# Query norms computed as rows beside the key norms and turned on VectorE, with new queue orders

**Profiler page.** One profiled execution on the slowest core, in us unless ns is written; L12 is line 12 of the kernel. 1 busy time (PEld: TensorE's weight loads), 2 busy tenths in 40 slices (PEclk: granted clock), 3 DMA queues, 4 the chain that ended last, 5 costly groups with the idle time before them and its releaser, 6 DMA issues.

```text
span 414.2 us, 19013 instructions; the slowest of 8 cores (404.8 to 414.2 us)
## 1 busy us (share of the span) xinstructions
PE 361.2 (87%) x7897; PEld 295.7 (71%) x7897; DVE 276.8 (67%) x825; ACT 285.5 (69%) x906; POOL 210.5 (51%) x245
## 2 busy tenths in 40 slices
PE   6799997899969897989889986999898998697885
PEld 5567676778858786777768875888787897465564
DVE  1578716676747776676757665676666764899576
ACT  2188834788858887787788966888888864375451
POOL 1135617775755766484757575476556200267100
PEclk8699999999989999999999998999999999899999
DMA  6994015000061004300150005100000000000000
GB/s 135 318 335 164 2 33 172 7 3 3 3 207 54 3 3 157 106 3 5 37 201 25 6 3 206 54 5 3 5 5 3 4 2 2 1 2 0 2 2 13
DMA packets 10480, 23.74 MB, mean 57 GB/s; under 512 B 1086, under 2 KB 8476, under 8 KB 9628
## 3 DMA queue, kind: packets, MB, share of 16 engines
q1 hardware_dynamic: 10396, 22.54, 17.1%
HBM read 22.40 MB, written 0.13 MB: 54 GB/s over the span
## 4 chain that ended last, share of the span: by engine, by line
PE 59%; ACT 14%; DVE 12%; issue 9%; DMA 2%; POOL 2%; SPq 1%; DVEq 0%; ACTq 0%; POOLq 0%
PE PS L493 10%; PE PS L574 7%; ACT SH L723 6%; PE PS L587 4%; PE PS L548 4%; PE PS L528 3%; PE PS L1060 3%; PE PS L515 3%; PE PS L1088 3%; PE PS L612 3%; PE PS L625 3%; PE PS L531 2%; PE PS L1076 2%; PE PS L634 2%; DMA MAT<-in_mats 2%
## 5 line engine op out<-in xcount | busy, mean ns | idle before, releaser
L723 ACT ACTIVATE SH<-PS,nb,rq 128x64 f32<-128x64 f32 x192 | 75.1, 401 | 10.2 <-DVE nb L841 10.1
L984 POOL TENSOR_TENSOR qk<-t,rt 128x512 f32<-128x512 f32 x48 | 61.4, 1279 | 17.2 <-DVE t L814 15.8
L994 POOL TENSOR_TENSOR SH<-SH,rs 128x256 f32<-128x256 f32 x48 | 29.5, 614 | 76.1 <-DVE rs L850 75.9
L974 POOL TENSOR_TENSOR rt<-rt,LT 128x512 f32<-128x512 f32 x48 | 61.1, 1273 | 5.1 <-DVE rt L804 5.1
L493 PE MATMUL PS<-XS,WL 128*128 128x128 f32 x384 | 54.0, 284 | 2.7 <-DVE XS L917 1.1
L493 PEld LDWEIGHTS PS<-XS,WL 128*128 128x128 f32 x384 | 46.5, 191 | 7.4 <-DVE t L814 2.8
L574 PE MATMUL PS<-lpt,lv 32*64 32x64 f32 (+1 forms) x1728 | 36.6, 222 | 12.7 <-issue 9.4
L574 PEld LDWEIGHTS PS<-lpt,lv 32*64 32x64 f32 x1728 | 31.2, 134 | 19.9 <-issue 16.9
L685 ACT ACTIVATE sq<-PS 128x512 f32<-128x512 f32 x48 | 28.5, 593 | 15.9 <-DVE rt L804 15.9
L814 DVE TENSOR_TENSOR t<-PS,LT 128x512 f32<-128x512 f32 x48 | 32.6, 680 | 8.5 <-ACT sq L685 8.2
L723 ACT ACTIVATION_READ_ACCUMULATOR SH<-PS,nb,rq 128x1 f32 x192 | 38.3, 199 | 0.0
(11 more groups left out here) (200 smaller groups left out, 830.9 us busy)
## 6 DMA issues: line engine op xcount, KB each, us to landing
WL<-in_wl SPq DMA_DIRECT2D x6, 2048.0 KB, 9.5
WB<-in_w SPq DMA_DIRECT2D x8, 512.0 KB, 8.2
W<-in_f SPq DMA_DIRECT2D x6, 341.0 KB
WM<-in_wmod SPq DMA_DIRECT2D x2, 384.0 KB, 7.0
W<-in_f SPq DMA_DIRECT2D x6, 128.0 KB
TAB<-in_tabs SPq DMA_DIRECT2D x1, 512.0 KB, 8.1
WG<-in_wgu SPq DMA_DIRECT2D x2, 128.0 KB, 7.3
W<-in_f SPq DMA_DIRECT2D x6, 42.5 KB
```

The source lines that it names most:

```text
L723: x = e.activation(pe_[:, p, u * DH:(u + 1) * DH], PS[:, B_ITEM[n % 2], u * DH:(u + 1) * DH], ACT.Exp, bias=nb[:, p, u:u + 1], scale=rq[:, ...
L974: e.tensor_tensor(x, x, table, ALU.mult).then_inc(s_t2, 1)
L984: e.tensor_tensor(qk[:, :, 2 * g:2 * g + 2, WIN + j * HALF:WIN + (j + 1) * HALF], *(x[:, p, :].rearrange("p (i c n) -> p i c n", i=2, c=2) ...
L994: e.tensor_tensor(pn[:, p, 0:256].rearrange("p (g k) -> p g k", g=4), pe_[:, p, 0:256].rearrange("p (g k) -> p g k", g=4), rs[:, p, 0:4].u ...
```

**Timings so far.**

- three runs: 416.19, 419.04, 436.53 us, median 419.04
- the profiled execution: 416.44 us, its slowest core's span 414.2 us
- TensorE matmul busy: 361.2 us (87%)
- ScalarE busy: 285.5 us (69%)
- VectorE busy: 276.8 us (67%)
- GpSimd busy: 210.5 us (51%)
- chain that ended last, by engine: PE 59%, ACT 14%, DVE 12%, issue 9%

**Computes.**

```python
def l2norm(t):
    return t / jnp.maximum(jnp.linalg.norm(t, axis=-1, keepdims=True), 1e-12)
...
def attn_layer(x, Wqkv, qs, ksc, Wo):          # 16 heads of 64, n = 256 tokens
    q, k, v = jnp.split(x @ Wqkv, 3, -1)        # then split into heads
    q, k = l2norm(q) * qs, l2norm(k) * ksc
    q = q * cos * scale + rotate_half(q) * sin * scale
    k = k * cos * inv + rotate_half(k) * sin * inv
    out = local_attention(q, k, v)              # windows of 32, each sees itself and the one before, softmax of 8 q.k
    return out @ Wo
...
for i in range(6):
    x = attn_layer(shift_tokens(x), ...) + x
    x = ffn_layer(shift_tokens(x), ...) + x     # LayerNorm, W1, a * gelu(gate), W2
```

**Modification.** The sums of the squared queries no longer come from 16 matmuls of one column each. The four matmuls that sum the squared keys take the squared queries as well (256 columns in place of 128), so that both norms come as rows. ScalarE takes Ln and Exp of 256 columns in place of 132. VectorE then transposes the 32x32 blocks of the query rows into `tq` and picks one column of each, which gives the four columns that the softmax scales need. Buffers `kn`, `rl` and `tq` are laid out for it, and the row maxima are put where the norms were. Besides, the lists of all engines are reordered, in the local layers and in both blocks of full attention; in TensorE's local list the feed-forward's second matmul (`down`) now stands at the end of a round, and `hidden` before `gate`.

```diff
@@ -112,7 +112,8 @@
         t1, rt, sq = (sb(v, [P, 2, 4 * HALF]) for v in ("t1", "rt", "sq"))
         lpt = sb("lpt", [P, 2, 4 * DH])
         qk = sb("qk", [P, 2, PAIRS, WIN + S])
-        kn = sb("kn", [P, QUADS, WIN + S + 8])
+        kn = sb("kn", [P, QUADS, HALF + WIN + S])
+        tq = sb("tq", [P, 3, HALF])
         lv_ = sb("lv", [P, 2, 2, INNER])
         c2 = sb("c2", [P, HALF])
         rstd = sb("rstd", [P, HALF])
@@ -120,7 +121,7 @@
         hg = sb("hg", [P, 3, HALF])
         ga = sb("ga", [P, 3, HALF])
 
-        rl = sb("rl", [P, 2, HALF + 4])
+        rl = sb("rl", [P, 2, 2 * HALF])
         qkT = sb("qkT", [P, PAIRS, 2, S])
         vb = sb("vb", [P, PAIRS, 2, P])
         mx = sb("mx", [P, 2, 16])
@@ -201,6 +202,7 @@
         s_rn = sem("s_rn")
         s_pz = sem("s_pz")
         s_rq = sem("s_rq")
+        s_tq = sem("s_tq")
         s_tk = sem("s_tk")
         s_vev = sem("s_vev")
         s_sc = sem("s_sc")
@@ -443,9 +445,11 @@
             l, r = divmod(n, 2 * QUADS)
             return l, r // QUADS, r % QUADS
 
-        def norm_columns(n):
-
-            return (4 * DH + HALF, 4 * DH) if place(n)[1] else (4 * DH, 4 * DH + 4)
+        def queries_and_keys(n):
+
+            l, j, g = place(n)
+            x = kn[:, g, 0:HALF]
+            return bass.AP(x.tensor, x.offset, [x.ap[0], [HALF + WIN + j * HALF, 2], [1, HALF]])
 
         def windows(x):
 
@@ -467,7 +471,7 @@
 
         B_VALUES = B_V - 1, B_V
 
-        TOP = 4 * DH + HALF + 4
+        TOP = 4 * DH
 
         def local_pe(e):
 
@@ -518,18 +522,14 @@
 
             def norms(n):
 
-                p, (queries, keys) = n % 2, norm_columns(n)
+                p = n % 2
                 e.wait_ge(s_sq, n + 1)
                 if n >= 2:
                     e.wait_ge(s_exp, n - 1)
-                for u in range(4):
-                    for c, r, q in HEADS:
-                        a = c * HALF + u * WIN
-                        e.matmul(PS[q, B_ITEM[p], queries + u:queries + u + 1], sq[r, p, a:a + WIN],
-                                 ONES[r, r.start:r.start + 1], start=True, stop=True)
+                squared = sq[:, p, :].rearrange("p (i c n) -> p c i n", i=2, c=2)
                 for c, r, q in HEADS:
-                    i = e.matmul(PS[q, B_ITEM[p], keys:keys + HALF], ONES[r, r.start:r.start + WIN],
-                                 sq[r, p, (2 + c) * HALF:(3 + c) * HALF], start=True, stop=True)
+                    i = e.matmul(PS[q, B_ITEM[p], 4 * DH:4 * DH + 2 * HALF].rearrange("p (i n) -> p i n", i=2),
+                                 ONES[r, r.start:r.start + WIN], squared[r, c, :, :], start=True, stop=True)
                 i.then_inc(s_ssq, 1)
 
             def scores(n):
@@ -616,7 +616,9 @@
             def hidden(f):
 
                 l = f // 2
-
+                if f % 2 == 0:
+                    e.wait_ge(s_wf[l % 2], 48 * (l // 2 + 1))
+                e.wait_ge(f_h, f + 1)
                 e.wait_ge(s_vev, before["project_v"])
                 if before["values"]:
                     e.wait_ge(s_oev, before["values"])
@@ -664,14 +666,14 @@
                          WB[:, 2 * INNER + t * P:2 * INNER + (t + 1) * P], start=True, stop=True).then_inc(s_early, 1)
 
             rounds([
-                (down, 1, -2), (values, 4, -3), (project, 4, 0), (scores, 4, -1), (half_centre, 1, 0),
-                (project, 4, 1), (project_v, 4, 0), (project, 4, 2), (norms, 4, 0), (norms, 4, 1),
-                (half_variance, 1, 0), (values, 4, -2), (scores, 4, 0), (project_out, 4, -3), (early, 8, 0),
-                (values, 4, -1), (scores, 4, 1), (project_out, 4, -2), (project_out, 4, -1), (norms, 4, 2),
-                (early, 8, 1), (centre, 1, -1), (project, 4, 3), (early, 8, 2), (variance, 1, -1),
-                (early, 8, 3), (early, 8, 4), (project_v, 4, 2), (early, 8, 5), (scores, 4, 2),
-                (values, 4, 0), (gate, 1, -1), (hidden, 1, -1), (norms, 4, 3), (project_out, 4, 0),
-                (early, 8, 6), (early, 8, 7)],
+                (project, 4, 0), (scores, 4, -1), (project_v, 4, 0), (project, 4, 1), (project, 4, 2),
+                (norms, 4, 0), (half_variance, 1, 0), (values, 4, -2), (project_out, 4, -3), (early, 8, 0),
+                (norms, 4, 1), (early, 8, 1), (early, 8, 2), (scores, 4, 0), (values, 4, -1),
+                (scores, 4, 1), (project_out, 4, -2), (project_out, 4, -1), (early, 8, 3),
+                (project_v, 4, 2), (early, 8, 4), (norms, 4, 2), (centre, 1, -1), (project, 4, 3),
+                (early, 8, 5), (variance, 1, -1), (early, 8, 6), (values, 4, 0), (early, 8, 7),
+                (scores, 4, 2), (hidden, 1, -1), (gate, 1, -1), (norms, 4, 3), (project_out, 4, 0),
+                (down, 1, -1), (values, 4, 1), (half_centre, 1, 1)],
                 (half_centre, half_variance, early))
 
         def local_act(e):
@@ -697,19 +699,17 @@
 
             def norms(n):
 
-                (l, j, g), p, at = place(n), n % 2, min(norm_columns(n))
+                p = n % 2
                 e.wait_ge(s_ssq, n + 1)
-                e.activation(rl[:, p, :], PS[:, B_ITEM[p], at:at + HALF + 4], ACT.Ln, bias=KC[:, 0:1],
+                e.activation(rl[:, p, :], PS[:, B_ITEM[p], 4 * DH:4 * DH + 2 * HALF], ACT.Ln, bias=KC[:, 0:1],
                              scale=NSCALE).then_inc(s_ln, 1)
                 e.wait_ge(s_ln, n + 1)
                 if n >= 4:
 
                     e.wait_ge(s_tk, n - 3)
-                if n >= 8:
-                    e.wait_ge(s_rq, n - 7)
-                to = WIN + j * (HALF + 4) - 4
-                e.activation(kn[:, g, to:to + HALF + 4], rl[:, p, :], ACT.Exp, bias=KC[:, 1:2],
-                             scale=-0.5).then_inc(s_rn, 1)
+                    e.wait_ge(s_tq, n - 3)
+                e.activation(queries_and_keys(n), rl[:, p, :].rearrange("p (i n) -> p i n", i=2), ACT.Exp,
+                             bias=KC[:, 1:2], scale=-0.5).then_inc(s_rn, 1)
 
             def exps(n, h):
 
@@ -784,14 +784,14 @@
                 e.activation(vb[:, t, 0, :], PS[:, B_EARLY[t % 2], 2 * HALF:3 * HALF], ACT.Copy).then_inc(s_eev, 1)
 
             rounds([
-                (norms, 4, -1), (exps_high, 4, -2), (evac, 4, -3), (squares, 4, 0), (half_square, 1, 0),
-                (exps_low, 4, -1), (exps_high, 4, -1), (half_deviation, 1, 0), (squares, 4, 1),
-                (evac_v, 4, 0), (norms, 4, 0), (evac, 4, -2), (squares, 4, 2), (norms, 4, 1), (evac, 4, -1),
-                (exps_low, 4, 0), (exps_high, 4, 0), (evac_early, 8, -2), (evac_early, 8, -1),
-                (exps_low, 4, 1), (exps_high, 4, 1), (evac_early, 8, 0), (spread, 1, -1), (norms, 4, 2),
-                (evac_early, 8, 1), (evac_early, 8, 2), (deviation, 1, -1), (evac_early, 8, 3),
-                (squares, 4, 3), (evac_v, 4, 2), (gate_table, 1, -1), (evac, 4, 0), (evac_early, 8, 4),
-                (evac_early, 8, 5), (gates, 1, -1), (exps_low, 4, 2)],
+                (exps_low, 4, -2), (evac, 4, -3), (exps_high, 4, -2), (evac_early, 8, -1),
+                (half_square, 1, 0), (squares, 4, 0), (evac_v, 4, 0), (exps_low, 4, -1),
+                (half_deviation, 1, 0), (exps_high, 4, -1), (squares, 4, 1), (norms, 4, 0),
+                (evac_early, 8, 0), (evac, 4, -2), (evac_early, 8, 1), (norms, 4, 1), (evac_early, 8, 2),
+                (squares, 4, 2), (evac, 4, -1), (exps_low, 4, 0), (evac_early, 8, 3), (exps_high, 4, 0),
+                (exps_low, 4, 1), (evac_early, 8, 4), (exps_high, 4, 1), (evac_v, 4, 2), (spread, 1, -1),
+                (evac_early, 8, 5), (norms, 4, 2), (deviation, 1, -1), (evac, 4, 0), (evac_early, 8, 6),
+                (squares, 4, 3), (gate_table, 1, -1), (gates, 1, -1), (norms, 4, 3)],
                 (evac_early, half_square, half_deviation))
 
         def local_dve(e):
@@ -821,8 +821,13 @@
                 e.wait_ge(s_rn, n + 1)
                 if n >= 4:
                     e.wait_ge(s_exp, n - 3)
-                at = WIN + S if j else WIN - 8
-                e.tensor_reduce(rq[:, n % 4, :], kn[:, g, at:at + 8].rearrange("p (i u) -> p u i", i=2),
+                p = n % 2
+                if n >= 2:
+                    e.wait_ge(s_rq, n - 1)
+                e.transpose(tq[:, p, :], kn[:, g, 0:HALF]).then_inc(s_tq, 1)
+                e.wait_ge(s_tq, n + 1)
+                e.tensor_reduce(rq[:, n % 4, :],
+                                tq[:, p:3:2 - p, :].rearrange("p i (u k) -> p u i k", u=4)[:, :, :, 0],
                                 AX.X, ALU.min).then_inc(s_rq, 1)
 
             def maxima(n):
@@ -832,7 +837,7 @@
                 top = PS[:, B_ITEM[p], TOP:TOP + 4]
                 e.wait_ge(s_rn, n + 1)
                 e.wait_ge(s_sc, n + 1)
-                e.scalar_tensor_tensor(out=found, in0=windows(kn[:, g, j * HALF:j * HALF + WIN + HALF]), scalar=LARGEST,
+                e.scalar_tensor_tensor(out=found, in0=windows(kn[:, g, (1 + j) * HALF:(2 + j) * HALF + WIN]), scalar=LARGEST,
```

(101 more changed lines are left out.)

**Estimate beforehand.** TensorE was taken as the limit in the local layers, ScalarE not far behind. From 419 us, 7 to 8 us were taken off and 2 to 3 us given back: about 413 us, between 403 and 422 us.

**Effect.** The kernel now needs 4.0% less time.

The changed kernel takes 402.01 us (median of 4 runs, 400.73 to 404.71) against 417.62 us for the kernel before in the same comparison (4 runs): ratio 0.9599, 95% interval 0.9553 to 0.9645. The forecast was 413 us, 403 to 422 us.

What follows compares the result with a forecast made beforehand.

Steps and rivals of the forecast that it cites:

- TensorE gains 0.13 to 0.2 us an item, 6 to 9 us: Norms in the local layers: one-column query matmuls (0.36 us) go, wider key matmuls add 0.23 us; 48 items.
- ScalarE's 0.2 us: Softmax scales: 124 more columns in Ln and Exp cost 0.1 us each, 0.2 us an item, 10 us in all.
- VectorE's transpose: Query norms on VectorE: an added transpose of 128 columns, under 0.3 us.
- 2 to 3 us that TensorE was to give back: Chain's stretch of ScalarE Exps near a half's end: a fifth of the items pay for ScalarE's added time.
- The way to 425 us: Strongest contrary case: ScalarE's 0.2 us and the longer norm-to-scale way enter the chain on most items, adding some 6 us.
- The new orders are worth nothing on balance: Queue orders: stages move around bubbles at each half's end, no work removed; spread some 6 us either way.
- the windows with 90% busy: Local layers: TensorE busy 28.9 of 30 us at 80 to 110 us, 27.0 at 140 to 170 us; taken as limit.

**Why the prediction missed, and what the runs showed.**

The forecast was 413 us with a range down to 403 us; the kernel takes 402.0 us, against 417.6 us before. The direction was right. The step that failed is the list of what the change removes on TensorE: it held the matmuls' time, 6 to 9 us, and not their instructions, so that the gaps in which TensorE had no instructions, worth 12.5 us of the local layers, stood in the sum at nothing.

**The main cause.** TensorE was short of instructions in the kernel before. Averaged over the cores, it stood still for 13.0 us of the local layers (the six layers of windowed attention and feed-forward, 275 us before) in gaps that no engine and no data transfer released; after the change it is 0.5 us. The 48 gaps over 0.6 us of the eight cores each ended 1.2 to 1.9 us after a 16 KB packet with 256 TensorE instructions had landed, and the gaps of all cores lie at only 21 places of the program, whose distances are multiples of about 251 counted instructions: the boundaries of the packets. The change takes 3,072 of 15,794 instructions out, a fifth. The Trainium skill, "Runtime: NRT & Kernel Launch", section "Instruction fetch mechanics", says that instructions come in 16 KiB blocks of 256, and the packets of this trace agree. It also calls the cost of passing such a boundary mostly hidden; in the kernel before the runs show 13.0 us of it in the open, and the measurement decides.

Three findings show the cause. With the 16 one-column matmuls put back beside the new ones the kernel took 425.0 us; with one long matmul in their place, which kept TensorE longer (0.40 against 0.28 us an item) with 4 instructions for 64, it took 412.1 us. With the kernel before left as it was, one-column matmuls and orders, and 1,152 instructions saved in the value projection, whose own TensorE time hardly moved (24.6 to 24.0 us), it took 409.6 us in place of 419.0 us in the same comparison. In that run the gaps fell from 13.0 to 6.6 us. And in the run with the short matmuls put back TensorE stopped for 2.31 us in the middle of a group of 32 records, where no semaphore stands.

**"TensorE gains 0.13 to 0.2 us an item, 6 to 9 us."** Too high for what was meant, the matmuls' own time: two items fell from 1.14 to 1.01 us, 0.07 us an item, and all 48 from 30.1 to 26.0 us, 4 us in all. The added columns were priced about right; the short matmuls that went were not, at 0.36 us where the timeline before has 0.27 us from their start to that of the wide ones. It was far too low for what TensorE gained. So the number came as near as 413 us partly because a term too large stood in for one that was missing.

**ScalarE's 0.2 us and VectorE's transpose.** Ln and Exp were each to take 0.1 us longer, and the added transpose under 0.3 us. These sizes were right: Ln went from 374 to 482 ns, Exp from 405 to 508 ns, and the transpose takes 304 ns. Of the 2 to 3 us that TensorE was to give back by waiting for them, less can be said: its waits on other engines in the local layers grew by 5.4 us, from 9.8 to 15.2 us. But they also grew where ScalarE and VectorE got nothing to do, from 9.8 to 11.7 us with the value projection in fewer matmuls, and the run with one long matmul has 10.1 us, so a part of the growth is only that TensorE comes to the same waits sooner. How much of it is ScalarE's 0.2 us is not shown. The way to 425 us, on which this added time eats the gain on most items, did not come about.

**"The new orders are worth nothing on balance."** This held within the noise. The new norms with the old orders took 403.9 us, and the old norms with the new orders 421.2 us, ratio 1.0036. In the local layers the orders do gain, 3.9 us under the new norms (261.1 to 257.2 us, 2.0 us of it gaps), but the time falls only by 1.9 us, within what the intervals of the two ratios leave open. A part is given back ahead of the local layers, which begin at 63.8 us with the old orders and at 65.6 us with the new (mean of the cores).

**The sum.** As forecast it was 419 less 7 to 8, plus 2 to 3, which is 413 to 415 us; its middle is 414 us, and 413 us its low end. As measured, the local layers lost 17.9 us (275.1 to 257.2 us): 12.5 us of gaps, less 5.4 us of added waits, plus 10.1 us in which TensorE had work under way for less long (251.6 to 241.5 us); idle times under 0.15 us make up the rest. About 4 us of the 10.1 are the norms. The rest goes at least in part to the clock, as an estimate: behind a gap of 4.2 us it was granted at 0.50 (1.2 GHz) for 3.3 us, and from 66 to 340 us the cores before had 0.97 to 0.99 of it, those after 0.99 to 1.00 from 66 to 324 us, which over 270 us is some 3 to 5 us. Outside the local layers something was given back, about 2 us by the medians and 4 us in the two profiled executions (mean of the cores).

**What could have been read.** The page before gave 9% of the chain to "issue", and the view of waits had `PE PS L574 <- issue: 9.4, 5, 4.0`: ahead of the values matmuls alone five waits, 9.4 us together and the longest of 4.0 us, released by nothing. The prediction took the windows with 90% busy for a full TensorE and did not ask what the other 10% was. Had it asked, 3,072 instructions fewer would have been the first term of the sum.

**What to carry to other kernels.**

Count TensorE's instructions as well as its time: an fp32 matmul was four in this kernel, with one column or with 256. Where TensorE idles for 1 to 4 us with no releaser, an instruction packet lands shortly ahead of its return and the gaps of all cores lie at the same few instructions, merge small matmuls, even at equal or somewhat longer TensorE time, and at the stage where it is easiest. Once the gaps are gone, the same edit is worth nothing (it lost 6 us here), so measure the gaps first.

**What was not expected of the hardware.**

TensorE can outrun its instruction packets: 4.2 us passed with 0.23 us of work while DMA was at a share of 0.99 with weights, and the halved clock that followed (0.50 for 3.3 us) added to the bill. Weights are not needed for it: 21 of the 48 gaps over 0.6 us came with hardly a transfer under way, though every gap over 1.8 us came with weights moving. The gap ends 1.2 to 1.9 us after the packet has landed, in all 48 cases, so landing isn't yet use. And the gaps differ by core: within one execution of the kernel before the eight cores had from 9.8 to 17.1 us of them and spans from 404.8 to 414.2 us, where the one with the fewest gaps was also the shortest.
